# Aggregated messages summed in turned form, and one stage for node update and routing

### What does this kernel compute?

```python
# x: 6250 x 256, edges (src, dst) with weights; MUL = 64
mid_s = concatenate([m0a, m0b], axis=1)               # 100000 x 128
mid_v = concatenate([m1a, m1b], axis=1)               # 100000 x 128 x 3
ns = segment_sum(mid_s, src, N);  nv = segment_sum(mid_v, src, N)
dn = rsqrt(maximum(deg, 1.0))
os_ = (ns * dn) @ w2_s * inv2 + sc_s                  # 6250 x 64
ov  = (nv * dn) "nud,uv->nvd" w2_v * inv2 + sc_v      # 6250 x 64 x 3
os_ *= rsqrt(mean(os_ ** 2) + EPS) * g_s
ov  *= rsqrt(mean(ov ** 2) + EPS) * g_v
x = x + [os_, ov] + mix(xn)                           # mix: linear attention and its mlp
# mixture of experts, 8 experts of 977 rows each
h = layernorm(x)
probs = softmax(h @ gate_w + gate_b);  idx = argmax(probs)
pos = cumsum(one_hot(idx)) at idx - 1                 # place of a row in its expert
buf[idx, pos] = h                                     # dropped where pos >= capacity
x = x + prob * (relu(buf @ w1 + b1) @ w2 + b2)[idx, pos]
```

### Which lines change?

In the sums the message becomes the stationary operand and the 128x128 indicator the moving one: four matmuls of 128x128 for each tile in place of one of 128x512, so that each node tile's sums arrive transposed. `stage_gnn` and `stage_route` are replaced by `stage_finish`, in which every engine goes through 92 slots; in each slot it does the steps that are due for tiles at fixed lags behind the slot number (product at 0, squares at 1, scaling by the gain at 10, statistics at 20, normalisation at 29, transposes at 30, gate at 32) and the steps of a group of 7 when its lag comes up. All loops of the stage are unrolled. The node update has no transposes and no copy out of PSUM for them; the squares are made by ScalarE in place of VectorE; the results are kept in the `sums` array, in which the normalised rows are also written, in place, and scattered from there. The experts' buffers move into the same array. The routing's operations for a group are the same but for the copy of the normalised rows into the scattered array, and the layer norm's scale is worked out by group and not at once for all 49 tiles.

```diff
         with ExitStack() as sums:
             k.sums = sums.enter_context(nc.sbuf_tensor("sums", [P, NT * CNT], F32))
             stage_sums(k)
-            stage_gnn(k)
-        with ExitStack() as experts:
-            expert_weights(k, experts)
-            stage_route(k)
+            expert_weights(k, sums)
+            stage_finish(k)
             stage_experts(k)
...
@@ -1169,9 +1168,10 @@
                             if q % 2 == 0:
                                 wait(pe, eq_ready, i * DUOS + m)
                                 wait(pe, msg_ready, i * DUOS + m)
-                            nc.tensor.matmul(pO[:, bass.ds(at[q], CNT)], eq[:, m % 4, g % 2, :],
-                                             msg[:, m % 4, g % 2, 0:8, :].rearrange("p a c -> p (a c)"),
-                                             start=False, stop=True, skip_group_check=True).then_inc(summed.sem, 1)
+                            for a in range(4):
+                                add = nc.tensor.matmul(pO[:, bass.ds(at[q] + a * P, P)], msg[:, m % 4, g % 2, 2 * a:2 * a + 2, :].rearrange("p b u -> p (b u)"),
+                                                       eq[:, m % 4, g % 2, :], start=False, stop=True, skip_group_check=True)
+                            add.then_inc(summed.sem, 1)
...
+def stage_finish(k):
...
-    assert NG * T == NT and NG % 2 == 1 and T % 2 == 1
+    GAIN, STATS, NORM = 10, 20, 29
+    SLOTS = NT + NORM + 14
+    assert NG * T == NT and NG >= 5
...
+        tile = k.sums[:, :].rearrange("p (n c) -> p n c", c=CNT)
+        o, o2, tn = tile[:, :, D:2 * D], tile[:, :, 0:D], tile[:, :, 0:W]
+        junk = o2
...
+        def tile_at(slot, lag):
+            return range(max(slot - lag, 0), min(slot - lag + 1, NT))
+        def group_at(slot, lag):
+            q, u = divmod(slot - lag, T)
+            return (q,) if u == 0 and 0 <= q < NG else ()
...
                 for q in range(NG):
+                    after(sp, with_sc, (q - 1) * T - 1)
+                    sp.dma_start(sc[:, q % 2], k.sctab[q * T * P:(q + 1) * T * P, :].rearrange("(t p) c -> p t c", p=P)).then_inc(sc_in[q % 2], 16)
+                    if q == 1:
+                        for ch in range(2):
+                            sp.dma_start(gw[:, ch, :], t["L0_ffn_gate_w"][ch * P:(ch + 1) * P, :]).then_inc(gate_in, 16)
+                        sp.dma_start(gb[:, :], t["L0_ffn_gate_b"].partition_broadcast(P)).then_inc(gate_in, 16)
+                    if q in (2, 3):
+                        n += load_expert_weights(k, sp, q - 2, q - 2, ahead_in)
...
                     a, b = q * T, min((q + 1) * T, NT - 1)
                     sp.dma_start(k.out[a * P:b * P, :].rearrange("(t p) d -> p t d", p=P), k.acc[:, a:b, :]).then_inc(kept_out, 16)
                 sp.dma_start(k.out[(NT - 1) * P:N, :], k.acc[0:k.LAST, NT - 1, :]).then_inc(kept_out, 16)
@@ -1671,10 +1479,9 @@
                 nc.gpsimd.memset(valid[:, :], 1.0)
                 nc.gpsimd.memset(base[:, :], 0.0)
                 nc.gpsimd.memset(before[:, :], 1.0)
...
+                def add_acc(q):
+                    wait(pool, gained, q)
+                    r, of = k.acc[:, group(q), :], o2[:, group(q), :]
+                    nc.gpsimd.tensor_tensor(r[:, :, 0:MUL], r[:, :, 0:MUL], of[:, :, 0:MUL], ALU.add)
+                    for d in range(3):
+                        v = r[:, :, MUL + d::3]
+                        m = nc.gpsimd.tensor_tensor(v, v, of[:, :, (d + 1) * MUL:(d + 2) * MUL], ALU.add)
+                    m.then_inc(added.sem, 1)
+                for slot in range(SLOTS):
+                    for q in group_at(slot, GAIN + T):
+                        if q < NG - 1:
+                            add_acc(q)
+                    for q in group_at(slot, NORM + 13):
+                        wait(pool, rows_ready, q)
+                        for n in range(q * T, (q + 1) * T):
+                            pool.indirect_dma_start(k.buf, bass.IndirectOffsetOnAxis(ap=rows[:, n:n + 1], axis=0), tn[:, n, :], None)\
+                                .then_inc(scattered, 16)
                 pool.wait_ge(scattered, 16 * NT)
             @block.vector
...
+                def combine(n):
+                    q, u = divmod(n, T)
+                    if u == 0:
+                        dve.wait_ge(sc_in[q % 2], (q // 2 + 1) * 16)
+                    wait(dve, through, n)
+                    nc.vector.scalar_tensor_tensor(out=o[:, n, :], in0=pG[n % 2][:, 0:D], scalar=dn[:, n:n + 1], in1=sc[:, q % 2, u, :],
+                                                   op0=ALU.mult, op1=ALU.add).then_inc(with_sc.sem, 1)
...
+                def mean_squares(q):
+                    wait(dve, squares, q)
+                    nc.vector.tensor_scalar_add(mse[:, :, :], ms[:, :, :], LN_EPS).then_inc(eps_in.sem, 1)
+                def inverses(q):
+                    wait(dve, rms_ready, q)
+                    after(dve, gained, q - 1)
+                    nc.vector.reciprocal(inv[:, :, :], rms[:, :, :]).then_inc(inv_ready.sem, 1)
+                    wait(dve, inv_ready, q)
+                def gain_of(n):
+                    q, u = divmod(n, T)
+                    for h, (a, b) in enumerate(((0, MUL), (MUL, D))):
+                        m = nc.vector.scalar_tensor_tensor(out=o2[:, n, a:b], in0=o[:, n, a:b], scalar=inv[:, h, u:u + 1],
+                                                           in1=gain[:, a:b], op0=ALU.mult, op1=ALU.mult)
+                    if u == T - 1:
+                        m.then_inc(gained.sem, 1)
+                def add_last(q):
+                    wait(dve, gained, q)
...
+                def statistics(n):
+                    if n % T == 0:
+                        wait(dve, added, n // T)
+                    m = nc.vector.bn_stats(stats[:, n, :], k.acc[:, n, :])
+                    if n % T == T - 1:
+                        m.then_inc(stat.sem, 1)
+                def variance(q):
...
+                    nc.vector.scalar_tensor_tensor(out=shift[:, group(q)], in0=mean[:, :], scalar=-1.0, in1=r,
+                                                   op0=ALU.mult, op1=ALU.mult).then_inc(ln_ready.sem, 1)
                 def wide(a):
                     return a.unsqueeze(2).to_broadcast([P, T, X])
@@ -1730,23 +1608,18 @@
...
+                for slot in range(SLOTS):
+                    for n in tile_at(slot, 0):
+                        combine(n)
+                    for n in tile_at(slot, GAIN):
+                        gain_of(n)
+                        if n == NT - 1:
+                            add_last(LAST)
+                            for n_ in range(LAST * T, NT):
+                                statistics(n_)
+                    for n in tile_at(slot, STATS):
+                        if n < LAST * T:
+                            statistics(n)
+                    for q in group_at(slot, T + 1):
+                        mean_squares(q)
+                    for q in group_at(slot, T + 2):
+                        inverses(q)
+                    for q in group_at(slot, STATS + T):
+                        if q < LAST:
+                            variance(q)
+                    for q in group_at(slot, STATS + T + 1):
+                        if q < LAST:
+                            scales(q)
+                        if q == LAST - 1:
+                            variance(LAST)
+                            scales(LAST)
+                    for q in group_at(slot, NORM + 10):
+                        centre(q)
+                    for q in group_at(slot, NORM + 11):
+                        choose(q)
+                    for q in group_at(slot, NORM + 13):
+                        place_rows(q)
             @block.scalar
...
+                def square(n):
+                    q, u = divmod(n, T)
+                    if u == 0:
+                        after(act, eps_in, q - 1)
+                    wait(act, with_sc, n)
+                    for h, (a, b) in enumerate(((0, MUL), (MUL, D))):
+                        m = nc.scalar.activation(junk[:, n, a:b], o[:, n, a:b], ACT.Square, scale=(b - a) ** -0.5, accum_out=ms[:, h, u:u + 1])
+                    if u == T - 1:
+                        m.then_inc(squares.sem, 1)
...
+                def norm(n):
+                    if n % T == 0:
+                        wait(act, ln_ready, n // T)
+                    nc.scalar.activation(tn[:, n, 0:D], k.acc[:, n, :], ACT.Identity, scale=rstd[:, n:n + 1], bias=shift[:, n:n + 1])\
+                        .then_inc(tn_ready.sem, 1)
+                def turn_copy(n):
+                    wait(act, turned, n)
+                    after(act, gated, n - 2)
+                    nc.scalar.copy(tT[:, n % 2].rearrange("p a b -> p (a b)"), pT[n % 2][:, 0:D]).then_inc(turned_ready.sem, 1)
...
+                for slot in range(SLOTS):
+                    for n in tile_at(slot, NORM):
+                        norm(n)
+                    for n in tile_at(slot, NORM + 2):
```

(143 more changed lines are left out.)

358 lines of the change are left out of this document (64 added, 294 removed).

### What did one profiled run look like?

One profiled execution on the slowest core, in us unless ns is written; L12 is line 12 of the kernel. 1 busy time (PEld: TensorE's weight loads), 2 busy tenths in 40 slices (PEclk: granted clock), 3 DMA queues, 4 the chain that ended last, 5 costly groups with the idle time before them and its releaser, 6 DMA issues. The chain is left out here.

```text
span 3239.8 us, 59015 instructions
## 1 busy us (share of the span) xinstructions
PE 2768.2 (85%) x11769; PEld 1624.1 (50%) x11823; DVE 2259.6 (70%) x7510; ACT 1864.4 (58%) x4415; POOL 2004.5 (62%) x1957
## 2 busy tenths in 40 slices
PE   1997999999999999798888888888897954999997
PEld 0885555555655555333333333333333853565664
DVE  3897777777777776598888889889895963223222
ACT  6785555555555555477777777777774232222222
POOL 4564777777777777577777777777773325233222
PEclk9998999999999999899999999999999655999998
DMA  7642333333333333465656566566666142122210
GB/s 190 240 163 102 130 124 129 126 127 125 125 129 125 129 127 123 144 199 192 198 188 194 189 203 199 188 196 198 203 200 108 57 161 95 56 62 93 78 63 9
DMA packets 238289, 460.59 MB, mean 142 GB/s; under 512 B 53014, under 2 KB 152874, under 8 KB 237976
## 3 DMA queue, kind: packets, MB, share of 16 engines
q0 software_dynamic: 88240, 239.90, 22.8%
q1 hardware_dynamic: 148390, 219.08, 21.2%
q10 hardware_dynamic: 1600, 0.92, 0.1%
HBM read 291.03 MB, written 175.44 MB: 144 GB/s over the span
## 5 line engine op out<-in xcount | busy, mean ns | idle before, releaser
L1172 PE MATMUL s_pO<-s_msg,s_eq 128*128 128x512 f32 x1664 | 903.1, 625 | 159.3 <-DVE s_msg L1143 122.3
L1049 POOL DMA_INDIRECT s_y<-ysctab,s_w x832 | 874.0, 1051 | 266.1 <-issue 238.6
L785 POOL DMA_INDIRECT rec<-e_rec,e_place x784 | 758.6, 968 | 264.7 <-issue 206.1
L1094 ACT COPY sums<-s_pO x832 | 481.7, 579 | 285.6 <-PE s_pO L1172 268.5
L1172 PEld LDWEIGHTS s_pO<-s_msg,s_eq 128*128 128x128 f32 x1664 | 293.3, 193 | 555.0 <-issue 541.5
L1133 DVE TENSOR_TENSOR s_ev<-s_y,s_w 128x384 f32<-128x384 f32 x416 | 229.1, 551 | 155.4 <-DMA s_y<-ysctab,s_w 142.7
L950 PE MATMUL e_pW<-e_fc,e_h 64*128 64x256 f32 x1568 | 299.1, 461 | 2.5 <-DVE e_rec L879 2.3
L1168 PE MATMUL s_pO<-s_zero_b 128*128 128x512 bf16 x780 | 300.3, 385 | 0.0
L1075 ACT ACTIVATE s_eq<-iota,s_w 128x128 f32<-128x128 f32 x832 | 288.1, 396 | 10.0 <-DMA s_w<-rec 10.0
L878 DVE TENSOR_SCALAR e_rec<-e_pW,e_shb 128x128 f32<-128x128 f32 x392 | 135.8, 346 | 212.8 <-PE e_pW L950 211.8
L2091 PE MATMUL x_pH<-x_xT,x_w 128*128 128x489 f32 (+1 forms) x512 | 221.5, 592 | 19.4 <-ACT x_hid L1995 18.4
(11 more groups left out here) (303 smaller groups left out, 4986.0 us busy)
## 6 DMA issues: line engine op xcount, KB each, us to landing
s_w<-rec SPq DMA_DIRECT2D x208, 528.0 KB
s_y<-ysctab,s_w POOLq DMA_INDIRECT x832
ysctab<-n_ysc SPq DMA_DIRECT2D x49, 256.0 KB, 2.1
rec<-e_rec,e_place POOLq DMA_INDIRECT x784
buf<-e_zeros SPq DMA_DIRECT2D x48, 172.0 KB
x_w<-in_L_ffn_w SPq DMA_DIRECT2D x16, 512.0 KB, 5.1
x_w<-in_L_ffn_w SPq DMA_DIRECT2D x8, 1024.0 KB, 7.3
x_xb<-buf SPq DMA_DIRECT2D x8, 952.0 KB
```

The source lines that it names most:

```text
L785: pool.indirect_dma_start(k.rec, bass.IndirectOffsetOnAxis(ap=place[:, j, g:g + 1], axis=0), rec[:, j, g, :], None).then_inc(sent[j].sem, 16)
L1049: pool.indirect_dma_start(y[:, s_, :], None, k.ytab, bass.IndirectOffsetOnAxis(ap=w[:, c_, q, D + 1:D + 2].bitcast(I32), axis=0)).then_inc ...
L1094: nc.scalar.copy(k.sums[:, bass.ds(to, CNT)], pO[:, bass.ds(at, CNT)]).then_inc(kept.sem, 1)
L1172: nc.tensor.matmul(pO[:, bass.ds(at[q], CNT)], eq[:, m % 4, g % 2, :], msg[:, m % 4, g % 2, 0:8, :].rearrange("p a c -> p (a c)"), start=F ...
```

### What were the times without the change?

| what | us |
|---|---|
| median of 3 runs (lowest, highest) | 3227.85 (3225.88, 3306.01) |
| profiled execution, own time | 3241.59 |
| profiled execution, span | 3239.8 |
| PE busy (share of the span) | 2768.2 (85%) |
| DVE busy | 2259.6 (70%) |
| POOL busy | 2004.5 (62%) |
| ACT busy | 1864.4 (58%) |
| PE busy with the transposes of the sums (L1573) | 41.1 |
| DVE busy with the wide copy in routing (L1743) | 14.1 |

### What happened to the run time?

New time over old: 1.0387, so slower.

| | before | changed |
|---|---|---|
| median us (lowest, highest) | 3228.20 (3225.88, 3306.01), 4 runs | 3374.36 (3339.31, 3402.32), 4 runs |
| ratio, 95% interval | | 1.0387 (1.0346 to 1.0429) |
| profiled execution, own time | 3241.59 | 3402.32 |
| profiled execution, span | 3239.8 | 3400.6 |
| sums, first clearing matmul to last sum | 1334.7 to 2485.4: 1150.7 | 1340.1 to 2684.8: 1344.7 |

The kernel became slower by 3.9%; the ratio leaves out executions that are more than 1.5% above the fastest of the same kernel. The profiled execution is the slowest of the four, so its loss, 161 us of span, is somewhat larger than that of the median. It divides cleanly: 5 us ahead of the sums, 194 us in the sums, and 39 us won back in the new stage.

The account below looks back on a forecast made before the run. The prediction took GpSimd, at 1.37 us a tile, to bound the sums, with node update, gap and routing after them. 3228 us plus 5 for stalls minus 47 gained there gave 3186 us, between 3140 and 3235.

Parts of the forecast that it names:

- The sums keep their length, or lose up to 20 us: Sums stage: bounded by GpSimd at 1.37 us a tile, it keeps its length or loses up to 20 us; 5 put.
- The turned product costs TensorE at most 1.27 us a tile: Sums: eight 128-column passes, 1.05 us elsewhere, plus 0.22 us of clearing, stay under GpSimd's 1.37 us.
- The strongest way to the other side: Sums: TensorE's sequencer costs another 0.3 us a tile, adding 166 us, about 3347 us; slower by over 2%: chance 0.09.
- Node update, gap and routing: Stretch from 2493 to 2720 us, after the sums: about 180 us in place of 227, a gain of 47.
- the work that stays: Node update and routing: some 115 to 125 us remain on either VectorE or TensorE after the change removes work.
- 3228 + 5 - 47: Whole kernel: 3228 us before, plus 5 for stalls in the sums, minus 47 gained after them, giving 3186 us.

### Why was the prediction wrong?

**The main cause.** The changed kernel is slower because the gathers of the sums, GpSimd's work, which the diff doesn't touch, took 1069.4 us instead of 874.0: 76 instead of 7 of the 832 gathers took over 1.5 us, up to 6.3 us, in place of 1.03 us, because VectorE's operations held them off. How many are held is decided by some 10 ns between the two engines: of the gathers that start within 24 ns ahead of the fourth or sixth of VectorE's seven operations for two tiles of messages (a duo), or within 16 ns behind it, the median start is 5 ns ahead in the kernel before and 5 ns behind in the changed one. Two runs show that this decides: the changed kernel with 17 ns more VectorE work per duo of messages took 3205.5 us, 0.981 (0.975 to 0.986) of the kernel before, with 2 long gathers, and the kernel before with 8 ns less took 3444.4 us, 1.052 (1.045 to 1.059) of itself, with 90. What moves the starts in the changed kernel is less certain. Its scatters of records, in unchanged code ahead of the sums, take 976 ns against 968, and its shortest gather 949 ns against 942; that this is the cause of the shift is inferred from its size and direction, as no run changed it alone.

**The sums keep their length, or lose up to 20 us.** This is the step that failed: the sums lost 194 us in the profiled execution. I named the engine that sets them, GpSimd at 1.37 us a tile, and then took its 874.0 us as a constant because its code doesn't change. The mean of 1051 ns hid a race between the two engines: the kernel before already had gathers of 4.6 us among gathers of 1.03 us, and one view of the least, median and longest gather would have shown it. With seven of them the risk had a price that could be read, up to 3.6 us for each further one.

**The turned product costs TensorE at most 1.27 us a tile, under GpSimd's 1.37.** Right at full clock: there two clearings in a row start 1.13 us apart in the changed kernel (1810.75 and 1811.88 us), against 1.08 before. At a granted clock of 0.50 a tile took 2.14 us, over GpSimd's 1.37, which the bound left out. It cost little: the turned product alone in the kernel before gave a ratio of 1.0015 (0.9953 to 1.0077).

**The strongest way to the other side was TensorE's sequencer, with 3347 us.** The figure came close to the measured 3374, but by luck and for a wrong reason: TensorE was busy for 1066 of the 1345 us of the sums and waited for messages, and the turned product alone cost at most 0.8%. A range from 3140 to 3235 gave this side 9% by a mechanism which the runs rule out at that size, and nothing to the one that acted.

**Node update, gap and routing shrink from 227 to about 180 us, a gain of 47.** The direction was right and the size a little off: the new stage took 190.9 us from its first matmul (2692.67 us) to its last scatter (2883.58 us), and from the last sum to the experts' first matmul the time fell from 253.9 to 215.2 us, by 38.7. What I had too low is the work that stays, 115 to 125 us on either engine: TensorE was busy for 150 us and VectorE for 131. For TensorE the clock accounts for much of it: the granted clock was 0.50, its level of 1.2 GHz, through the whole new stage, where the node update of the kernel before still had 0.66, and TensorE was busy for 106 of the first 111 us. The products took 88.5 us instead of 70.9. On VectorE the scaling by the gain took 42.1 us instead of 31.6: 9 of its 98 operations took 0.9 to 4.4 us, all of them while GpSimd was adding results to `acc`. There VectorE seems to be the one held off. No run takes the gain of 39 us apart further.

**Sum.** 3228 + 5 - 47 should have been 3228 + 194 - 39 by the profiled execution, with another 5 us ahead of the sums, 3388 us; the median is 3374. Where the race was moved out of the way by 17 ns, the sums took 1147.0 us, the kernel 3205.5 us, and the remaining gain against the kernel before on that chip was 62 us. The new stage is about 38 of them (216.1 us from the last sum to the experts, against 253.9 in the profile of the kernel before, on another chip); the rest is probably long gathers of the kernel before, whose number on that chip I have not seen.

**What stays open.** Why a program whose last stage is written otherwise lengthens scatters that are executed 1 to 2 ms earlier, in unchanged code, isn't known. Not every indirect DMA is longer: the experts' gathers take 1005 ns against 1013. The experts' stage isn't needed for it (the two kernels without it show 969 and 979 ns), and the turned product isn't either (967 ns with it alone, 981 without it in the changed kernel). Inside the new stage nothing was taken apart. Nor is the exact moment inside a gather known at which it must be ahead of VectorE: of the gathers that start up to 16 ns behind such an operation, the kernel before still got 17 of 18 through, the changed one 28 of 132, and even within 2 ns behind it is 15 of 15 against 8 of 20. That the two engines compete for a port is the reading that fits, with the Trainium skill, "SBUF — State Buffer", section "SBUF: two separate sides", beside it: there, an engine that comes second is blocked until the other has finished. The trace agrees for some and goes beyond it for most: of the 125 gathers over 1.3 us in the changed kernel, 52 ended 0.82 to 0.83 us after a VectorE operation in the midst of VectorE's work, nearly all of them after being held for one operation, but 73 ended that long after a pause. One of 4.59 us outlasted eleven VectorE operations, each of which had started before the one ahead of it had ended. What decides between the two kinds isn't known.

### What carries over to other kernels?

When GpSimd issues the DMAs that set a stage while VectorE works without pauses on operations with two SBUF inputs, look at the least, median and longest of those DMAs before trusting their mean: a few at two to six times the median can mark a race that a change elsewhere in the program can move. Test such a race by making one VectorE operation some nanoseconds longer or shorter, or by a short pause per round if the engine has the time (ten semaphore counts were 0.65 us per 2.35 us round here, and too much). And time a change only after the race is out of the way on both sides: here the same change measured 1.039 with it and 0.981 with 17 ns of useless work added. Even the 0.981 has it out of the way on one side only, as the kernel before keeps its own long gathers.

### What did the runs show of the hardware that was not expected?

- A GpSimd gather that VectorE holds off often doesn't get in between VectorE operations that follow closely (next start 0.47 us after a 0.55 us operation's start). In the changed kernel 49 were let in after one operation and took 1.3 to 1.5 us, but 73 of the 76 longer ones end 0.82 to 0.83 us after the start of a pause; one of 0.04 us was enough. The lengths of these are set by VectorE's cycle of 2.35 us: 1.57, 2.25, 3.92, 4.59 and 6.27 us.
- It goes the other way as well: in the new stage, VectorE operations that scale by the gain took up to 4.39 us beside GpSimd's additions, where the median of the 98 is 0.41 us.
- A few nanoseconds decide: 8 ns less VectorE work per duo of 2.35 us raised the time by 5.2%.
- The time of an indirect DMA from GpSimd depends on the program around it: the scatters of records took 967 to 972 ns in the mean in five profiles with the old last stages, 976 to 981 ns in five with the new one.
- TensorE's clock fell with it. After TensorE had been idle for 3.46 us, until 1804.62 us, the granted clock was 0.50 (1.2 GHz) up to 1810.7 us and the changed kernel's tiles followed each other at 2.14 us (clearings at 1806.48, 1808.62 and 1810.75 us), and then at 0.98 of the full clock at 1.13 us; the granted clock over the sums is 0.94, against 0.98 in the kernel before and 0.99 in the changed one with 17 ns more work. GpSimd's idle time between gathers didn't grow (264.0 us against 266.1), so the lower clock isn't what lengthened the sums.
